# A transformer layer with mixture-of-experts on eight cores: nine row buffers for seven, reciprocals spread between row sums, six converted pieces per expert for two

## The chip, the cores and the metric

One Trainium2 chip, all 8 cores. Each core takes one batch element of 2048 rows and does the whole layer for it, with no traffic between the cores. The metric is the device time in microseconds of the slowest core.

## The reference

```python
# per batch element: x is [2048, 1024]
q, k, v = x@Wq+bq, x@Wk+bk, x@Wv+bv            # 16 heads of 64, rotary embedding on q and k
ctx = softmax(q k^T / 8 + causal mask) v
x = layernorm(x + ctx @ Wo + bo)
logits = relu(x @ Wr1 + br1) @ Wr2 + br2        # router, 8 experts, top 2
out = silu(x @ Ws1 + bs1) @ Ws2 + bs2           # shared expert, every row
for e in range(8):
    out += w[:, e] * (silu(x @ We1[e] + be1[e]) @ We2[e] + be2[e])   # w is 0 outside the top 2
x = layernorm(x + out)
```

The first matrices of the shared expert and of each expert are 1024 x 4096, the second 4096 x 1024, all float32 in memory; TensorE works on bfloat16.

## The kernel before

**Attention.** TensorE walks 320 steps (8 pairs of heads, 40 key tiles each). Between them it takes "fillers" from a list: the projections of the next pair, and in the last pair the output projection. A table (`GOAL`, `UAT`) says how many fillers are done by which step, and VectorE and POOL (GpSimd) walk the same table. Every fourth part of a pair (a window) ends with two copies out of PSUM (`window_end`, L1376 and L1377), four reciprocals of the row sums (`recip`, L1383) and one product on POOL that writes the context (`normalise_ctx`, L688). The last window has number 31.

**Output projection and first norm.** For each of 16 row tiles tt there are two units of eight matmuls (`O`, L995) and, two tiles later, eight transposes of the normed tile (`T`, L977). Units alternate between two PSUM banks, so a unit starts when the one before the last has been copied out. The path of a tile: SP loads the rows of x into one of seven float32 row buffers (`load_xb`, L514); POOL adds the bias bo (`add_bo`, L693); VectorE adds the two halves of the projection (L1332) and takes the statistics (L1306 to L1314); POOL makes the reciprocal deviation (`rstd`, L698 and L700). Then tiles 0 to 7 are normed by VectorE and cast by POOL, tiles 8 to 15 are done by ScalarE alone (L1251 the bfloat16 copy `x2b`, L1253 the float32 rows), which also copies their transposes out (L1245). SP stores both forms (L527 `x2d`, L530 `x2bd`). A row buffer is loaded again when its tile has been stored, so `load_xb(tt + 6)` follows the stores of tile tt. ScalarE's x2b has four buffers; tile tt waits for the store of tile tt - 4. Tiles 0 to 7 fall inside the attention, 8 to 15 behind it.

**The feed-forward part** is 31 blocks of 256 rows: blocks 0 to 4 the shared expert, 5 to 27 the experts, 28 to 30 the shared expert again. A block uses 16 weight pieces of 128 x 4096 in the order m = 0 to 15 of `ORD` (kind 1: first matrix, L1123; kind 2: second, L1141), each in an SBUF slot of its own. POOL fetches them:

- in the attention POOL converts pieces from float32 to bfloat16 in DRAM (`convert`, L643): all 16 of the shared expert into `cvs`, then `CONV_E` = two pieces (m = 11 and 14) of each expert into `cve`, one at five places in each pair, 32 in all;
- `fetch_shared` (L719) loads the shared pieces: number 0 in the last pair, 1 to 5 right behind the last context product, the rest behind the output projection, where slots 0 to 3 wait for the stores of the row buffers that lie in them;
- the router's result is scattered (`tld`, L815) during blocks 1 and 2, and SP reads the list back (`tls`, L557) near the end of block 3. Behind it POOL gathers the rows of the first expert block (`xrow`), waits for all conversions, and from then on gathers the weights (L835) piece by piece as the block before frees the slot. If the next block has the same expert, the index is out of bounds and nothing moves. Converted pieces are read as bfloat16 from `cve`, the others as float32.

All DMAs of POOL go through one queue in order of issue (q0 in the profile), those of SP through another (q1); both are served by the same 16 DMA engines.

## Time and profile before

| | us |
|---|---|
| runs | 2406.78, 2412.07, 2760.23 (median 2412.07) |
| profiled execution | 2416.68 |
| its span, slowest core (core 5) | 2415.1 |
| spans of cores 0 to 7 | 2399.7, 2385.2, 2404.5, 2389.7, 2402.2, 2415.1, 2413.4, 2397.2 |
| TensorE busy, core 5 | 2286.7 (95%) |

Stages on core 5: attention to 528 us, the output projection from there to 591, shared blocks from 591 to 897, experts to about 2180, the last shared blocks and the second norm to the end. The times of the profile are those of core 5 where nothing else is said; PEclk is the granted clock of TensorE, 1.00 being 2.4 GHz and 0.50 being 1.2 GHz.

### The profile page before, as it was taken

The page shows a single profiled execution, that of the slowest core. Times are in us where ns is not written, and L with a number is a line of the kernel's source. Part 1 is how long each engine was busy: PE and PEld are TensorE (multiplying, and loading weights), DVE is VectorE, ACT ScalarE, POOL GpSimd, SP SyncE. Part 2 cuts the span into 40 slices and gives each one's busy share as a digit, 9 for nine tenths or more (in the row PEclk, how much of TensorE's full clock was granted, in tenths as well). Part 3 has the DMA queues.
Part 4 walks back from the last instruction along what each step waited for, and adds up shares of the span by engine and source line. Part 5 has one row for each costly group of instructions (what it writes and reads, how often), then busy time and mean ns, then how long its engine had stood idle before and what let it go on. Part 6 is the DMA issues. An engine that isn't in the chain of part 4 may idle for free.

```text
span 2415.1 us, 42632 instructions; the slowest of 8 cores (2385.2 to 2415.1 us)
## 1 busy us (share of the span) xinstructions
PE 2286.7 (95%) x16148; PEld 1425.5 (59%) x16148; DVE 541.0 (22%) x851; ACT 826.5 (34%) x1368; POOL 862.6 (36%) x885
## 2 busy tenths in 40 slices
PE   6999999886999997999999999999999999999997
PEld 3444443333666665666666666666666666666664
DVE  2555665573121110000000000000000000000464
ACT  2566666634232221222222222222222222222222
POOL 4545454662013032333333333333333333331342
PEclk9999999998999999999999999999999999999999
DMA  9988788266602299999911197398951599917763
GB/s 166 134 108 106 104 112 127 62 183 227 202 1 36 52 150 185 178 180 171 197 51 39 47 178 162 71 174 183 177 139 42 106 195 178 202 52 266 257 227 122
DMA packets 110851, 334.95 MB, mean 139 GB/s; under 512 B 51776, under 2 KB 52160, under 8 KB 88640
## 3 DMA queue, kind: packets, MB, share of 16 engines
q0 software_dynamic: 78576, 255.91, 57.4%
q1 hardware_dynamic: 32080, 76.32, 9.7%
q8 instruction: 137, 2.24, 0.4%
q14 instruction: 58, 0.48, 0.1%
HBM read 917.65 MB, written 83.93 MB: 415 GB/s over the span
## 4 chain that ended last, share of the span: by engine, by line
PE 88%; DVE 3%; issue 3%; DMA 2%; another core or an unknown queue 2%; ACT 1%; POOL 1%; SPq 0%; DVEq 0%; POOLq 0%; ACTq 0%
PE pS L1141 35%; PE pP L1123 24%; PE pC L1123 12%; PE pP L959 4%; PE pC L1057 3%; PE pS L1027 3%; PE pM L1061 2%; PE pP L936 2%; PE pP L995 1%; DMA rows<-x 1%; DMA xst<-x 1%; DVE sumS L1383 1%; PE pM L1156 1%; PE pS L1039 1%
## 5 line engine op out<-in xcount | busy, mean ns | idle before, releaser
L1141 PE MATMUL pS<-wsl,hb 128*128 128x512 bf16 x3968 | 892.6, 379 | 18.1 <-DMA wsl<-w2r,iw 15.9
L1123 PE MATMUL pP<-xT,wsl 128*128 128x256 bf16 x5296 | 648.4, 274 | 13.9 <-DMA wsl<-w1r,iw 6.1
L1141 PEld LDWEIGHTS pS<-wsl,hb 128*128 128x128 bf16 x3968 | 387.6, 98 | 442.3 <-issue 21.7
L1123 PEld LDWEIGHTS pP<-xT,wsl 128*128 128x128 bf16 x5296 | 518.0, 98 | 100.0 <-issue 16.8
L1265 ACT ACTIVATE hb<-pP,b1e 128x256 bf16<-128x256 f32 x491 | 233.9, 476 | 649.4 <-PE pP L1123 643.7
L1237 ACT ACTIVATE et<-pS,cst 128x1024 bf16<-128x1024 f32 (+1 forms) x320 | 298.1, 985 | 169.6 <-PE pS L1039 86.5
L1123 PE MATMUL pC<-xT,wsl 128*128 128x256 bf16 x2640 | 344.6, 274 | 6.7 <-DMA wsl<-w1r,iw 5.2
L835 POOL DMA_INDIRECT wsl<-w1r,iw x161 | 159.1, 988 | 378.5 <-PE pP L1123 208.4
L1123 PEld LDWEIGHTS pC<-xT,wsl 128*128 128x128 bf16 x2640 | 258.8, 98 | 50.4 <-issue 7.9
L835 POOL DMA_INDIRECT wsl<-w2r,iw x161 | 159.1, 988 | 338.2 <-PE pS L1141 295.7
L1265 ACT ACTIVATE hb<-pC,b1e 128x256 bf16<-128x256 f32 x245 | 116.7, 476 | 335.4 <-PE pC L1123 333.0
L1594 DVE COPY xT<-pM 128x1024 bf16<-128x1024 bf16 x46 | 31.8, 692 | 862.7 <-PE pM L1156 862.7
L1265 ACT ACTIVATE hb<-pP,b1s 128x256 bf16<-128x256 f32 x171 | 80.9, 476 | 212.6 <-PE pP L1123 194.0
L1437 DVE SCALAR_TENSOR_TENSOR yev<-pS,b2e 128x512 f32<-128x512 f32 x92 | 59.3, 686 | 418.6 <-PE pS L1141 388.5
L959 PE MATMUL pP<-xT,wqk 128*128 128x512 bf16 x512 | 134.3, 383 | 13.9 <-DVE vbuf L1353 10.2
L673 POOL TENSOR_TENSOR qc<-qb,ropec_s 128x512 f32<-128x512 bf16 x64 | 74.2, 1160 | 141.3 <-DVE qb L1344 124.4
L1383 DVE RECIPROCAL sumS<-sumS 128x128 f32<-128x128 f32 x128 | 116.0, 930 | 1.9
L1057 PE MATMUL pC<-et,vbuf 128*64 128x512 bf16 (+3 forms) x640 | 114.3, 359 | 1.5 <-DVE ctxS L1377 1.0
L1061 PE MATMUL pM<-et,ones_b 128*64 128x512 bf16 (+3 forms) x640 | 108.8, 347 | 0.0
L682 POOL TENSOR_TENSOR qkr<-qc,tsn 128x512 bf16<-128x512 f32 x64 | 80.6, 1265 | 75.3 <-DVE tsn L1362 75.3
L1027 PE MATMUL pS<-qkr,qkr 64*128 64x512 bf16 (+3 forms) x640 | 92.4, 349 | 8.0 <-ACT et L1237 7.2
L835 POOL DMA_INDIRECT wsl<-cve,iwc x46 | 45.5, 988 | 128.4 <-PE pS L1141 56.2
(164 smaller groups left out, 1341.4 us busy)
## 6 DMA issues: line engine op xcount, KB each, us to landing
wsl<-cvs POOLq DMA_DIRECT2D x32, 1024.0 KB
ysd<-yev SPq DMA_DIRECT2D x46, 512.0 KB
cvs<-w1r POOLq DMA_DIRECT2D x8, 1024.0 KB, 16.0
cvs<-w2r POOLq DMA_DIRECT2D x8, 1024.0 KB, 16.5
cve<-w1r POOLq DMA_DIRECT2D x8, 1024.0 KB, 13.3
cve<-w2r POOLq DMA_DIRECT2D x8, 1024.0 KB, 12.9
rows<-x SPq DMA_DIRECT2D x16, 512.0 KB, 5.9
x2d<-rows SPq DMA_DIRECT2D x16, 512.0 KB, 4.1
```

The costliest lines, as they stand in the source:

```text
L673: pool.tensor_tensor(qc[i % 2][:, :], qb[i % 2][:, :], ropec[:, g * 512:(g + 1) * 512], ALU.mult).then_inc(qc_rdy, 1)
L682: pool.tensor_tensor(qkr[n][t % 2][:, g * 512:(g + 1) * 512], qc[i % 2][:, :], tsn[i % 2][:, :], ALU.add).then_inc(rope_rdy, 1)
L835: pool.indirect_dma_start(out=out, out_offset=None, in_=table, in_offset=bass.IndirectOffsetOnAxis(index.bitcast(U32), 0), element_offset= ...
L959: mm = pe.matmul(pP[u % 2][:, :], wqk[n][t % 2][:, k * 128:(k + 1) * 128], xT[:, k * S + g * 512:k * S + g * 512 + 512], start=(k == 0), s ...
L1027: mm = pe.matmul(pS[s % 2][:, 512 * h + c0:512 * h + 512], kr[64 * h:64 * h + 64, kt * 128:(kt + 1) * 128], qr[64 * h:64 * h + 64, 512 * w ...
L1057: pe.matmul(pC[64 * h:64 * h + 64, c0:512], vbuf[:, vcol:vcol + 64], e[:, 512 * h + c0:512 * h + 512], start=first, stop=last, tile_positi ...
L1061: mm = pe.matmul(pM[64 * h:64 * h + 64, c0:512], ones_b[:, 0:64], e[:, 512 * h + c0:512 * h + 512], start=first, stop=last, tile_position= ...
L1123: mm = pe.matmul(ring[q % 3][:, 0:256], w[:, c * 1024 + k * 128:c * 1024 + k * 128 + 128], xT[:, k * S + col0:k * S + col0 + 256], start=( ...
L1141: mm = pe.matmul(pS[t][:, nn * 512:nn * 512 + 512], h[:, kc * 256 + t * 128:kc * 256 + t * 128 + 128], w[:, kc * 1024 + nn * 512:kc * 1024 ...
L1237: act.activation(out=et[s % 4].rearrange("p (h c) -> p h c", h=2)[:, :, c0:512], in_=pS[s % 2].rearrange("p (h c) -> p h c", h=2)[:, :, c0 ...
L1265: act.activation(out=hb[(8 * n + i) % 3][:, c * 256:(c + 1) * 256], in_=ring[q % 3][:, 0:256], func=AF.Silu, bias=bias[:, 4 * i + c:4 * i ...
L1383: dve.reciprocal(sumS[W % 2][:, sl], sumS[W % 2][:, sl]).then_inc(rec_rdy, 1)
```

## The change

It has three parts.

1. **Row buffers.** Nine in place of seven. The two new ones lie where the attention's temporaries tsn and qc were. `load_xb(tt + 8)` follows the stores of tile tt, and `add_bo(tt + 7)` follows rstd of tile tt (before: tt + 5). Since other tiles now end in other buffers, two of the shared slots change places in `SLOTS`, and the waits for stored buffers ahead of the late shared pieces follow.
2. **The last window.** Its four reciprocals are put one each ahead of the next four row sums on VectorE, and its context product comes behind rstd of tile 9 on POOL. The shared pieces 2 to 5, which waited for the end of attention, come behind it too; piece 1 only waits for the last score and is issued first.
3. **Conversions.** Six pieces of each expert (m = 2, 5, 8, 10, 12, 15): 64 conversions in place of 32. Six places per pair in the attention take 42 of them; the other 22 are issued in the shared blocks 0 to 3, and the weight gathers wait for all as before.

```diff
-SLOTS = (5, 6, 7, 8, 9, 10, 11, 12, 13, 14, 15, 3, 0, 1, 2, 4)
+SLOTS = (5, 6, 7, 8, 9, 10, 11, 12, 13, 14, 15, 3, 2, 0, 1, 4)
-CONV_E = (11, 14)
+CONV_E = (2, 5, 8, 10, 12, 15)
+NR = 9
-BO_AT = {STEPS * 7 + 2 + 2 * tt: tt for tt in range(7)}
+BO_AT = {STEPS * 7 + 2 + 2 * tt: tt for tt in range(NR)}
+    rows += [at(f"rows{7 + i}", [128, D], F32, A0 + 18432 + 4096 * i) for i in range(2)]
         def load_xb(tt):
-            if tt >= 7:
-                sp.wait_ge(x2b_rdy, tt - 6)
-                sp.wait_ge(x2_st[tt % 7], 16 * (tt // 7))
+            if tt >= NR:
+                sp.wait_ge(x2b_rdy, tt - NR + 1)
+                sp.wait_ge(x2_st[tt % NR], 16 * (tt // NR))
...
-            if tt >= 1 and tt + 6 < NT:
-                load_xb(tt + 6)
+            if tt >= 1 and tt - 1 + NR < NT:
+                load_xb(tt - 1 + NR)
...
-            if j < 7 and l in (2, 9, 17, 25, 32):
+            if j < 7 and l in (2, 8, 14, 21, 28, 34):
                 convert(1)
...
-                            if tt + 5 >= 7:
-                                add_bo(tt + 5)
+                            if tt >= 2:
+                                add_bo(tt - 2 + NR)
...
-        normalise_ctx(31)
-        pool.wait_ge(av_mm, NSTEP)
-        for n in range(1, 6):
-            fetch_shared(n)
+        pool.wait_ge(sc_mm, NSTEP)
+        fetch_shared(1)
+        last_window = [31]
...
+                if tt >= 9 and last_window:
+                    normalise_ctx(last_window.pop())
+                    pool.wait_ge(av_mm, NSTEP)
+                    for n in range(2, 6):
+                        fetch_shared(n)
...
+        for n, i in ((0, 7), (1, 2)):
+            pool.wait_ge(h_mm, l1_unit(n, 4 * i + 3) + 1)
+            convert(3)
...
         for n, i in [(1, i) for i in range(5, 8)] + [(2, i) for i in range(8)]:
+            if i in (0, 4, 7):
+                convert(2)
...
         assert scattered == 32
+        for i in range(0, 8, 2):
+            pool.wait_ge(h_mm, l1_unit(3, 4 * i + 3) + 1)
+            convert(2)
         convert(len(conv_seq))
...
+                        elif j2 == 0:
+                            act.wait_ge(x2_st[7], 16)
...
-        while quarters:
-            recip(*quarters.pop(0))
         while norms:
             norm_x2(norms.pop(0)[1])
         while u < TAIL0 + len(TAIL_KIND):
+            if quarters and TAIL_KIND[u - TAIL0][0] == "O":
+                recip(*quarters.pop(0))
```

**POOL at the end of attention.** `wsl` with a number is a weight slot, `mv` the statistics of a tile (its two rows are rstd), `rows` a row buffer; before, from the last context product to rstd of tile 10:

```order
L688 TENSOR_TENSOR ctxT_74<-ctxS1_156,sumS1_154 128x512
L719 DMA wsl6_49<-cvs 128x4096
L719 DMA wsl7_50<-cvs 128x4096
L719 DMA wsl8_51<-cvs 128x4096
L719 DMA wsl9_52<-cvs 128x4096
L719 DMA wsl10_53<-cvs 128x4096
L698 TENSOR_TENSOR mv0_124<-mv0_124,cst_113 128x1
L700 TENSOR_SCALAR mv0_124<-mv0_124,cst_113 128x1
L693 TENSOR_TENSOR rows6_98<-rows6_98,bo_b_64 128x1024
L698 TENSOR_TENSOR mv1_125<-mv1_125,cst_113 128x1
L700 TENSOR_SCALAR mv1_125<-mv1_125,cst_113 128x1
L693 TENSOR_TENSOR rows0_92<-rows0_92,bo_b_64 128x1024
```

The same place now:

```order
L721 DMA wsl6_49<-cvs 128x4096
L700 TENSOR_TENSOR mv0_126<-mv0_126,cst_115 128x1
L702 TENSOR_SCALAR mv0_126<-mv0_126,cst_115 128x1
L695 TENSOR_TENSOR rows6_98<-rows6_98,bo_b_64 128x1024
L700 TENSOR_TENSOR mv1_127<-mv1_127,cst_115 128x1
L702 TENSOR_SCALAR mv1_127<-mv1_127,cst_115 128x1
L690 TENSOR_TENSOR ctxT_74<-ctxS1_158,sumS1_156 128x512
L721 DMA wsl7_50<-cvs 128x4096
L721 DMA wsl8_51<-cvs 128x4096
L721 DMA wsl9_52<-cvs 128x4096
L721 DMA wsl10_53<-cvs 128x4096
L700 TENSOR_TENSOR mv2_128<-mv2_128,cst_115 128x1
```

Before, five weight loads stand ahead of all of the tail, and behind rstd of tile 9 an add_bo (of tile 14, buffer 0) stands ahead of rstd of tile 10. Now one load stands ahead, the add_bo of tile 15 (buffer 6) is the last one, and four loads and the context product stand between rstd of tiles 9 and 10.

**VectorE behind the last window's copies,** before (L1332 is a row sum's half, L1317 the copy of a transpose):

```order
L1376 COPY sumS1_154<-pM 128x512
L1377 COPY ctxS1_156<-pC 128x512
L1383 RECIPROCAL sumS1_154<-sumS1_154 128x128 x4
L1332 SCALAR_TENSOR_TENSOR rows1_93<-pP0,rows1_93 128x512
L1332 SCALAR_TENSOR_TENSOR rows1_93<-pP1,rows1_93 128x512
```

The same place now:

```order
L1395 COPY sumS1_156<-pM 128x512
L1396 COPY ctxS1_158<-pC 128x512
L1402 RECIPROCAL sumS1_156<-sumS1_156 128x128
L1351 SCALAR_TENSOR_TENSOR rows8_100<-pP0,rows8_100 128x512
L1402 RECIPROCAL sumS1_156<-sumS1_156 128x128
L1351 SCALAR_TENSOR_TENSOR rows8_100<-pP1,rows8_100 128x512
```

The first half sum of tile 8 has one reciprocal ahead of it in place of four; the other two go ahead of the two halves of tile 9.

**POOL in the shared blocks,** from the last shared piece to the first gathers, before:

```order
L719 DMA wsl4_47<-cvs 128x4096
L815 DMA tld<-tokid_s_112,dst_i0_139 5888x1 x16
L815 DMA tld<-tokid_s_112,dst_i1_140 5888x1 x16
L835 DMA xrow0_171<-x2bd,tls_141 128x1024
L835 DMA xrow1_172<-x2bd,tls_141 128x1024
L835 DMA wsl5_48<-w1r,iw_145 128x4096
```

The last part of the same place now, behind all but two of the scatters:

```order
L828 DMA tld<-tokid_s_114,dst_i1_142 5888x1 x2
L645 DMA cve<-w2r 32x16384 x3
L645 DMA cve<-w1r 32x16384
L645 DMA cve<-w2r 32x16384 x4
L852 DMA xrow0_173<-x2bd,tls_143 128x1024
L852 DMA xrow1_174<-x2bd,tls_143 128x1024
L852 DMA wsl5_48<-w1r,iw_147 128x4096
```

Eight conversions stand between the last scatter and the first gather, all issued in block 3; fourteen more stand ahead of and among the scatters.

## Rows read from the trace of the kernel before

**Rows 1.** Waits of TensorE, core 5: engine, line, releaser: us, times, longest
```profile
PE pS L1141 <- DMA wsl<-w2r,iw: 15.9, 7, 3.7
PE pP L995 <- ACT xT L1245: 14.8, 2, 14.6
...
PE pP L1123 <- DMA wsl<-w1r,iw: 6.1, 4, 3.0
...
PE pC L1123 <- DMA wsl<-w1r,iw: 5.2, 2, 2.9
PE pP L977 <- DVE rows L1332: 4.4, 1, 4.4
```
**Rows 2.** Timeline of TensorE at the end of attention: start, us, what [idle before]
```profile
536.92 1.01 PE L977 MATMUL pP<-identb_s,x2b 128*128 128x128 bf16 x8 [4.43 <-DVE rows L1332]
...
570.02 1.86 PE L995 MATMUL pP<-wo_a,ctxT 128*128 128x512 bf16 x4 [14.58 <-ACT xT L1245]
...
584.90 1.03 PE L995 MATMUL pP<-wo_b,ctxT 128*128 128x512 bf16 x4
```
**Rows 3.** Chain that ended last, 545 to 566 us: start, us, what
```profile
545.22 17.67 DMA rows<-x
563.03 2.34 POOL rows L693
```
**Rows 4.** Timeline of VectorE behind the last window
```profile
532.74 3.39 DVE L1383 RECIPROCAL sumS<-sumS 128x128 f32<-128x128 f32 x4
536.04 1.22 DVE L1332 SCALAR_TENSOR_TENSOR rows<-pP,rows 128x512 f32<-128x512 f32 x2
```
**Rows 5.** Stretches: PE, PEld, DVE, ACT, POOL busy (x), PEclk, DMA share, GB/s
```profile
567.00:570.00 3.00, 0.00 (x0) 0.01 (x1) 0.00 (x0) 2.96 (x4) 2.54 (x3) 0.50 0.05 20
...
882.00:888.50 6.50, 6.50 (x46) 4.30 (x44) 0.01 (x1) 1.80 (x4) 2.59 (x3) 1.00 1.01 166
956.00:959.50 3.50, 1.49 (x14) 1.38 (x15) 0.00 (x0) 0.31 (x1) 0.99 (x1) 1.00 1.00 316
755.00:840.00 85.00, 85.00 (x579) 56.48 (x578) 5.95 (x8) 22.69 (x48) 11.04 (x12) 1.00 0.12 26
```
**Rows 6.** Chain that ended last, where the last pair of attention begins
```profile
460.37 10.94 DMA rows<-x
```
**Rows 7.** Timeline of TensorE: end of block 4, last weight piece of block 5
```profile
890.36 7.07 PE L1141 MATMUL pS<-wsl,hb 128*128 128x512 bf16 x32
...
968.79 3.61 PE L1141 MATMUL pS<-wsl,hb 128*128 128x512 bf16 x16 [3.67 <-DMA wsl<-w2r,iw]
```
**Rows 8.** Waits of TensorE from 1000 to 2300 us, core 5
```profile
PE pS L1141 <- DMA wsl<-w2r,iw: 8.0, 4, 3.0
PE pP L1123 <- DMA wsl<-w1r,iw: 4.0, 3, 3.0
PE pC L1123 <- DMA wsl<-w1r,iw: 2.3, 1, 2.3
```
**Rows 9.** The same waits, core 6
```profile
PE pP L1123 <- DMA wsl<-w1r,iw: 5.5, 3, 2.9
PE pS L1141 <- DMA wsl<-w2r,iw: 4.5, 4, 2.6
PE pC L1123 <- DMA wsl<-w1r,iw: 1.4, 1, 1.4
```
**Rows 10.** The same waits, core 7
```profile
PE pC L1123 <- DMA wsl<-w1r,iw: 3.2, 1, 3.2
```
**Rows 11.** DMA from 160 to 400 us: queue's packets, MB, share; issues, median landing
```profile
q0 software_dynamic: 2336, 25.17, 79.1%
...
cve<-w1r POOLq DMA_DIRECT2D x7, 1024.0 KB, 12.7
```
**Rows 12.** The readback of the list, tile tls: its issue, and its landing
```profile
L557 SPq DMA_DIRECT2D tls<-tld x1: 672/672/672, 841.2 to 841.2; - x1
...
DMA to landing us min/median/max: 10.5/10.5/10.5
```
**Rows 13.** Timeline of POOL: the first gather behind it
```profile
853.74 1.04 POOL L835 DMA_INDIRECT xrow<-x2bd,tls  x1 [73.90 <-issue]
```

More of the change, by code:

```diff
@@ L402, in build_nc @@
     ctx_rdy = sem("ctx_rdy")
-    xb_ld = [sem(f"xb_ld{i}") for i in range(7)]
+    xb_ld = [sem(f"xb_ld{i}") for i in range(NR)]
     xb_rdy = sem("xb_rdy")
@@ L411, in build_nc @@
     x2b_rdy = sem("x2b_rdy")
-    x2_st = [sem(f"x2_st{i}") for i in range(7)]
+    x2_st = [sem(f"x2_st{i}") for i in range(NR)]
     x2b_st = [sem(f"x2b_st{i}") for i in range(4)]
@@ L522, in _ @@
         sp.wait_ge(p_ev, UBASE[8])
-        for tt in range(3, 7):
+        for tt in range(3, NR):
             load_xb(tt)
@@ L543, in load_xr @@
                          in_=x2d[T * 128:(T + 1) * 128, :]).then_inc(xr_ld[T % 2], 16)
-        for i in range(7):
-            sp.wait_ge(x2_st[i], 16 * len(range(i, NT, 7)))
+        for i in range(NR):
+            sp.wait_ge(x2_st[i], 16 * len(range(i, NT, NR)))
         load_xr(0)
@@ L707, in cast_x2b @@
             pool.wait_ge(x2f_rdy, tt + 1)
-            pool.tensor_copy(x2b[tt % 4][:, :], rows[tt % 7][:, :]).then_inc(x2b_rdy, 1)
+            pool.tensor_copy(x2b[tt % 4][:, :], rows[tt % NR][:, :]).then_inc(x2b_rdy, 1)
         def fetch_shared(n):
@@ L777, in _ @@
                     cast_x2b(tt)
-                if 7 <= tt + 5 < NT:
-                    add_bo(tt + 5)
+                if 2 <= tt and tt - 2 + NR < NT:
+                    add_bo(tt - 2 + NR)
+                if tt >= 9 and last_window:
[3 more added lines that the diff above has]
+                        fetch_shared(n)
             u += 1
+        assert not last_window
         pool.wait_ge(p_mm, U_O[(15, 1)] + 1)
@@ L785, in _, with stored @@
         pool.wait_ge(xb_rdy, NT)
-        pool.wait_ge(x2_st[2], 16 * 2)
+        def stored(*bufs):
+            for i in bufs:
+                pool.wait_ge(x2_st[i], 16 * len(range(i, NT, NR)))
+        stored(2)
         fetch_shared(11)
-        pool.wait_ge(x2_st[3], 16 * 2)
-        pool.wait_ge(x2_st[4], 16 * 2)
+        stored(0, 1)
         fetch_shared(12)
-        pool.wait_ge(x2_st[5], 16 * 2)
-        pool.wait_ge(x2_st[6], 16 * 2)
+        stored(3, 4)
         fetch_shared(13)
-        pool.wait_ge(x2_st[0], 16 * 3)
-        pool.wait_ge(x2_st[1], 16 * 3)
+        stored(5, 6)
         fetch_shared(14)
@@ L1330, in unit @@
                     dve.wait_ge(xb_rdy, tt + 1)
-                half = rows[tt % 7][:, nn * 512:nn * 512 + 512]
+                half = rows[tt % NR][:, nn * 512:nn * 512 + 512]
                 dve.scalar_tensor_tensor(half, bank[:, :], 1.0, half, ALU.mult, ALU.add).then_inc(p_ev, 1)
@@ L1334, in unit @@
                     dve.wait_ge(p_ev, evac_count(u))
-                    stats(tt, two(rows[tt % 7]))
+                    stats(tt, two(rows[tt % NR]))
                 return
```

17 lines of the change are left out of this document (9 added, 8 removed).

## The prediction

> **What bounds the kernel.** I read the page's shares of busy time first, then the waits of TensorE, then the timeline around its long gaps. TensorE is busy 95% of the span, the other engines under 40%, so only its gaps and the stretches at half clock can be won. Of them the change touches three: 14.8 us in which the output projection waits for ScalarE's copy of a transpose, 4.4 us in which it waits for row sums on VectorE, and 15.9 + 6.1 + 5.2 = 27.2 us in which blocks wait for gathered weights [rows 1]. The reader should see that the first is one gap of 14.58 us [rows 2], and that ScalarE is not its cause: the chain goes back through POOL's add_bo at 563.0 to a load of x that took 17.67 us [rows 3]. That load was issued behind five weight loads of 1 MB. POOL stood at add_bo of tile 14, and rstd of tile 10, ready long before, was queued behind it on POOL; ScalarE waited for that rstd, and its copy of the transpose stood behind on ScalarE.
>
> **Part 1, row buffers, with the moved loads of part 2.** The load of tile 15 is now issued with the stores of tile 7, where before that of tile 13 stood, ahead of the weight loads 2 to 5. No add_bo is left behind tile 8. The gap of 14.58 us goes. So does the half clock behind it: the clock stood at 0.50 in the gap [rows 5], and four matmuls took 1.86 us against 1.03 later [rows 2]; five such groups up to full clock are about 1.8 us more. Together 16.4 us. What is late next is ScalarE's x2b of tile 13, which waits for the store of tile 9's x2b. The stores of tile 8 went out just ahead of 545.22 us [rows 3]; those of tile 9 follow a tile later less what part 2 gives, about 547.5, just as the four weight loads start. An SP transfer in such a burst took up to 17.67 us [rows 3], which would land it at 565. Tile 13 needs it at about 562: the second unit of tile 12 starts at 570.02 - 14.58 - 2 = 553.4, and a tile and a half on (7 us) plus 1.5 us for statistics and rstd is tile 13's x2b. Without the burst there is no wait. Bounds 0 and 4 us, I take 1, since the burst has 4 MB in place of 5.
>
> The Trainium skill (DMA: Bandwidth & Descriptors, Queues, rings and completion order) says that a DMA engine takes turns between its queues, a packet at a time. By that rule the store is through in some microseconds, and the 1 us is 0. The x load of 17.67 us [rows 3] shows that SP's queue came far behind here, so the row is kept.
>
> At the start of the last pair six loads of x are issued where four were, behind a conversion that may not be done. The last of the four landed 10.94 us after its issue [rows 6], and POOL needs only the first two early, for the add_bo's ahead of the context product that the first O unit waits for. Bounds 0 and 3 us, I take 1. The two further add_bo's (2.34 us each [rows 3]) come behind that product, in POOL's idle time.
>
> **Part 2, reciprocals.** Four took 3.39 us, and the two half sums behind them let TensorE go on after 4.43 us [rows 2, 4]. With one ahead of the first sum, that sum ends 2.5 us sooner. But the other three now stand among the sums of tiles 8 and 9, where VectorE has little room, and at worst all 3.39 us come back as short waits. The gain is between 4.4 - 3.4 = 1 and 4.4 us; I take 2, its clock included. The context product has its factors behind the second half sum of tile 9 and is needed three tiles later: nothing. The weight pieces 2 to 5 are on their way from 548 and need four times 3.3 us (the rate is below), and piece 2 is used two pieces into block 0, which begins past 570: nothing.
>
> The boundary gives 16.4 - 1 - 1 + 2 = 16.4 us on core 5.
>
> **Part 3, in the expert blocks.** A gathered float32 piece moves 1.049 MB (as bfloat16) at 166 GB/s, 6.3 us; a converted one at 316 GB/s, 3.3 us, both with the DMA engines full [rows 5]. Four more converted pieces save 12 us per set of 16.
>
> For the sets after the first, the gathers start when the block before frees slots, so the saving is against the waits: 8.0 + 4.0 + 2.3 = 14.3 us on core 5 [rows 8], 11.4 on core 6 [rows 9], 3.2 on core 7 [rows 10]. No set there was late by more than about 7 us in sum, and by position of the pieces at least 9 are saved at each from m = 8 on, so I count all, with about 1.5 us of half clock behind them on cores 5 and 6: 16, 13 and 4 us. The bounds are these and zero.
>
> The first set is different, since its start is not free. Block 4 ends at 897.3 and a piece takes 3.46 us (7.07 for two, 3.61 for one) [rows 7]. The last piece of block 5 was thus due at 897.3 + 15 x 3.46 + 0.9 (two groups of transposes, one of which took 1.01 us at the lower clock [rows 2]) = 950.1 and began at 968.8: 18.7 us late. With 12 us saved it would be 6.7 late. Against that stand the conversions.
>
> **Part 3, the conversions themselves.** From 160 to 400 us, 22 of them and some small loads moved 25.17 MB and took 79.1% of 240 us [rows 11], so 7.5 us per MB, 7.9 us each. They are 174 us of that time and the small loads 16, so six per pair in place of five make (174 x 1.2 + 16)/240 = 0.94. That still fits, and TensorE waits for none of it: nothing. In the shared blocks the engines are nearly idle (0.12 from 755 to 840 us [rows 5]), and 22 conversions are 174 us. Block 4 began 56.3 us (16 pieces and the transposes) ahead of 897.3, block 3 55.4 ahead of that at 785.6, block 2 at 730. The last twelve are issued in twos behind pieces 6 and 12 of block 2 and 0, 3, 7 and 11 of block 3: at 754, 775, 789, 799, 813 and 827 us (times of before). From 775 on the queue hardly runs dry: ten times 7.9 us, to 854, and SP's stores and loads in between make it about 858. Before, the list is issued at 841.2, lands 10.5 us later [rows 12], and the first gather is issued at 853.7 [rows 13]. The weight gathers wait for all conversions and would start about 4 us later, the rows of x (needed at about 865) just in time. So the first set gains 12 - 4 = 8 us. Bounds: 12 if the conversions are done in time, -3 if each takes 9.2 us, since every 0.1 us is 1 us on ten. Core 7 waited less in its first set, so I take 4 there.
>
> The Trainium skill (HBM Reference, Specifications (TRN2)) gives a core of a pair about 358 GB/s when both stream. A conversion reads 2.1 MB and writes 1.05, an estimate of 8.8 us by that page, against 7.9 of the row; ten would end 9 us later and the first set would lose 1 us in place of gaining 8.
>
> **The sum,** against the profiled execution (2416.68, its span 2415.1): core 5: 16.4 + 8 + 16 = 40 us, to 2375; core 6 the same with 13: 37, to 2376; core 7, whose long gap was shorter by 2 us: 14.4 + 4 + 4 = 22, to 2375. The slowest is 2376, and 1.6 us around it make 2377.6. The median of the runs shown, 2412.07, is 4.6 below the profiled execution; I place the time between, at 2375, which is 1.5% below the median.
>
> **Rivals.**
> (a) The first set is free as well: the conversions end before the list is back, and the store of tile 9 is in time. For it: the engines are idle from 755 to 840. Against it: ten conversions lie back to back there. Core 7 has least to win, so the slowest core ends some 8 us lower: 2367, or 2363 where its first set too is rid of all waits.
> (b) The conversions run longer beside scatters, stores and the neighbour core, and the first gathers start 15 to 20 us late. For it: 12.7 us from issue to landing [rows 11]. Against it: two are in flight at a time, and the queue's share gives 7.9. Price: 11 to 16 us more than above: 2390. By the 8.8 us of the Trainium skill (HBM Reference, Specifications (TRN2)) it would be 2384.
> (c) The gap at the boundary is replaced: the stores of x2b land after the whole burst, for tiles 13 and 14. Price 4 to 10 us: 2383.
> (d) The change does not do what it says, the part of the weights: the waits remain because SP's stores and x gathers set the pace, not the pieces. Against it: the engines' share is 1.00 to 1.01 in the set [rows 5], and the pieces are what fills it. Price 16 us and the 8: 2399.
> (e) Slower than before: in the shared blocks, beside scatters and stores, a conversion takes as long as its landing, 12.7 us [rows 11] or more. Then ten end at 775 + 127 = 902, the first gathers start 48 us late, and TensorE loses 36 of them net of the 12 saved. The boundary and the later sets give back 16.4 + 16, so it is slower than before from about 12.3 us each, 2420 at 12.7, and 2% slower at 17. Against it: in attention, where 22 went through in 240 us, five of 12.7 us would not have fit in a pair.
>
> **Chances.** The forecast 0.60, (a) 0.12, (b) 0.12, (c) 0.07, (d) 0.05, (e) 0.04. The range of 2360 to 2394 takes in (a), (b) and (c). Over 2% is about what a measurement of this kernel can tell from no change, and 2% faster is 2364: half of (a) and some spread of the forecast, 0.12. Slower by over 2% is (e) in its strong form and what nobody thought of, 0.03. The rest, 0.85, is within 2%.
>
> **What would show it.** Right: no gap above 3 us on TensorE between attention and block 0, the load of tile 15 landing within 7 us, a wait of about 2 us where 4.43 stood; no add_bo behind tile 8; in block 5 waits of 8 to 12 us in sum, and under 2 us in all later sets; the first weight gather about 4 us later from block 4's start than before. Wrong: the DMA share near 1 up to the first gather and POOL waiting long past the list's landing (b, e); x2b of tile 13 late (c); waits in block 7 as before (d). A wait of over 5 us for the context at the first O unit would mean that the x loads were mis-sized.

## The result, and the profile after

The changed kernel takes 2514.56 us (median of 4 runs, 2509.72 the fastest) against 2410.94 of the kernel before on the same chip: a ratio of 1.0436, 95% interval 1.0407 to 1.0464. It is 4.4% slower. The forecast was 2375 us, and even the rival on the slow side stopped at 2420. In some executions the cores of one die show a lower granted clock and take longer (here one of four on either side, 2826.16 and 2760.23 us): medians in this document are of all runs, ratios of the others alone.

The waits of TensorE on core 0, the slowest of the changed kernel (engine, line, releaser: us in total, times, longest):

```profile
PE pM L1173 <- DMA xrow<-x2bd,tls: 55.6, 2, 52.3
PE pP L1012 <- POOL ctxT L690: 49.2, 1, 49.2
PE pS L1158 <- DVE yev L1456: 24.2, 2, 15.2
...
PE pP L994 <- DVE rows L1351: 2.0, 1, 2.0
PE pS L1158 <- DMA wsl<-w2r,iw: 1.8, 1, 1.8
...
PE pP L1140 <- DMA wsl<-w1r,iw: 1.5, 1, 1.5
...
PE pP L1012 <- ACT xT L1262: 0.4, 2, 0.2
```

Set against [rows 1], all that the change was to remove is gone: the 14.8 us for ScalarE's copy are 0.4, the 4.4 for the row sums 2.0, the 27.2 for gathered weights 3.3. Three waits that were not there stand in their place, 129 us in sum.

**The first stall** stands where the last pair of attention begins. GpSimd's timeline there, and the row of TensorE that it holds up (start, us, what [idle before]):

```profile
473.88 2.34 POOL L695 TENSOR_TENSOR rows<-rows,bo_b 128x1024 f32<-128x1024 f32 x1 [12.62 <-DMA rows<-x]
504.26 2.34 POOL L695 TENSOR_TENSOR rows<-rows,bo_b 128x1024 f32<-128x1024 f32 x1 [28.04 <-DMA rows<-x]
506.56 1.26 POOL L690 TENSOR_TENSOR ctxT<-ctxS,sumS 128x512 bf16<-128x512 f32 x1
513.20 2.34 POOL L695 TENSOR_TENSOR rows<-rows,bo_b 128x1024 f32<-128x1024 f32 x1 [5.38 <-DMA rows<-x]
515.75 2.34 POOL L695 TENSOR_TENSOR rows<-rows,bo_b 128x1024 f32<-128x1024 f32 x1 [0.21 <-DMA rows<-x]
518.04 1.26 POOL L690 TENSOR_TENSOR ctxT<-ctxS,sumS 128x512 bf16<-128x512 f32 x1
...
519.94 1.49 PE L1012 MATMUL pP<-wo_a,ctxT 128*128 128x512 bf16 x3 [49.21 <-POOL ctxT L690]
```

The wait is named after the context product, and the one that ends it is the second, at 518.04. It takes 1.26 us and was only queued: it stood on GpSimd behind four add_bo that waited 46.3 us in sum for rows of x, on which the product does not depend. The page gives 45.9 us as the median from issue to landing of these x loads. The reason is in the DMA view from 160 to 400 us:

```profile
q0 software_dynamic: 2423, 27.23, 99.9%
...
cve<-w1r POOLq DMA_DIRECT2D x4, 1024.0 KB, 40.9
```

[Rows 11] had 25.17 MB and 79.1% there, 12.7 us to landing. Queue 0 is now never empty, and it moves its MB in 8.8 us (240 x 0.999 / 27.23) where it took 7.5 on core 5 before. So a conversion (1.05 MB as bfloat16) costs 9.2 us, and a piece lands 40.9 us behind its issue, the time of some four others.

How the two queues share the engines is seen while the readback of the token list (some 5,900 elements, 23 KB) stands on SyncE's queue 1. The changed kernel from 900 to 970 us, and from 970 to 978 (packets, MB, share):

```profile
q0 software_dynamic: 340, 7.47, 93.8%
q1 hardware_dynamic: 339, 1.12, 5.8%
...
q1 hardware_dynamic: 5967, 0.36, 51.6%
```

As long as queue 0 has conversions, each queue moves the same number of packets, 340 and 339. One of a conversion's data is 32 KB, one of an x load 4 KB, one of the list a few bytes. Queue 1 gets through thousands only when queue 0 has run dry. At the last pair it is the same: from 480 to 485 us queue 0 moves 20 packets with 0.49 MB and queue 1 21 with 0.09, and the x loads end when the conversions do.

**The second and third** lie in the shared blocks. Stretches (PE, PEld, DVE, ACT, POOL busy (x), PEclk, DMA share, GB/s), to be read beside the 0.12 of [rows 5]:

```profile
480.00:520.00 40.00, 0.06 (x1) 0.20 (x3) 0.00 (x0) 0.00 (x0) 10.15 (x6) 0.50 0.92 170
...
640.00:720.00 80.00, 77.17 (x528) 49.44 (x536) 12.24 (x30) 26.86 (x48) 3.49 (x7) 1.00 0.82 170
720.00:800.00 80.00, 73.45 (x493) 49.43 (x503) 10.89 (x36) 20.10 (x44) 28.73 (x31) 0.98 0.84 81
800.00:880.00 80.00, 62.83 (x418) 41.91 (x425) 6.25 (x7) 16.82 (x36) 11.45 (x17) 0.89 1.01 92
880.00:960.00 80.00, 40.31 (x249) 25.33 (x253) 3.80 (x5) 9.47 (x20) 0.47 (x1) 0.78 1.01 118
```

And the list's readback (tile tls: its issue, its landing), with the gather that waits for it on GpSimd and TensorE's first transposes of block 4:

```profile
L559 SPq DMA_DIRECT2D tls<-tld x1: 376/376/376, 899.5 to 899.5; - x1
...
DMA to landing us min/median/max: 78.3/78.3/78.3
...
979.61 1.08 POOL L852 DMA_INDIRECT xrow<-x2bd,tls  x1 [99.14 <-issue]
...
984.71 1.01 PE L1173 MATMUL pM<-identb_s,xrow 128*128 128x128 bf16 x8 [52.27 <-DMA xrow<-x2bd,tls]
```

In [rows 12] the same 23 KB landed in 10.5 us, and the gather of [rows 13] went out at 853.74. Here the readback is issued 58 us later and takes 68 us more, since eight conversions are in flight beside it: the last of them, issued at 880.0, landed 95.5 us later, at 975.5, and the readback at 977.8. What SyncE waited for ahead of the readback:

```profile
SPq L558 <- DMA tld<-tokid_s,dst_i: 3.3, 1, 3.3
```

So of the 58 us only 3.3 are a wait for the scatters of the list. SyncE itself came to that point at 896, behind a store of block 3, and the blocks were late by then: by the first stall and by the waits for yev. The scatters had no room either. The last was issued at 813.1 and they were all in only just ahead of 899.5, so an earlier block 3 alone would have won little.

**Where the 102 us are.** A view of one line gives its first and last start on a core. From three such lines (the first matmul of the shared blocks, the first transposes of gathered rows, the last first-layer matmul) I took the mean over the eight cores; the same lines serve for all the runs below (for e5 cores 0 to 3 alone). A row is of one execution, and the runs are from several chips, on which the median of the kernel before lies between 2410.94 and 2420.84 us. The six kernels with five conversions per pair as whole DMAs begin block 0 at 574.6 to 577.0, so a difference of 2 us in that column says little:

| kernel | block 0 begins | blocks 0 to 3 take | block 4 begins | from there to the last |
|---|---|---|---|---|
| before | 590.1 | 273.8 | 863.9 | 1514.3 |
| changed | 619.5 | 359.8 | 979.3 | 1500.9 |
| e1, two pieces | 576.1 | 276.0 | 852.1 | 1518.9 |
| e12, reciprocals back | 577.0 | 276.9 | 853.9 | 1522.6 |
| e2, six pieces alone | 642.7 | 369.0 | 1011.7 | 1501.9 |
| e3, five per pair | 574.6 | 423.4 | 997.9 | 1501.1 |
| e4, halves | 613.3 | 371.9 | 985.2 | 1502.5 |
| e5, two converted, six gathered | 574.6 | 272.7 | 847.4 | 1494.8 |
| e6, six per pair, blocks free | 609.5 | 275.4 | 884.9 | 1494.5 |
| e7, four pieces | 575.8 | 310.7 | 886.6 | 1496.4 |
| e8, three pieces | 574.9 | 275.2 | 850.1 | 1505.9 |
| e9, four pieces, halves | 579.5 | 270.6 | 850.2 | 1502.1 |
| e10, four pieces, quarters | 580.0 | 273.4 | 853.4 | 1502.3 |
| e11, three pieces, halves | 578.6 | 275.6 | 854.2 | 1506.2 |
| e13, last eight left out | 621.2 | 293.0 | 914.2 | 1492.8 |
| e14, last eight after x | 619.2 | 294.0 | 913.2 | 1570.0 |
| e15, five pieces, halves | 575.4 | 332.1 | 907.5 | 1502.7 |

Changed against before: 29.4 us lost up to block 0, 86.0 in the shared blocks, 13.4 won behind them: 102 us.

### The profile page after: what moved, and what is told of

Same layout as the page of the kernel before. It is cut to its first block, busy times and chain, and to the rows that moved or that the text cites. A ratio compares the mean times of both kernels' runs of the same rounds, so it can differ in the third digit from the quotient of the medians.

```text
span 2508.2 us, 42392 instructions; the slowest of 8 cores (2495.3 to 2508.2 us)
## 1 busy us (share of the span) xinstructions
PE 2269.8 (90%) x15867; PEld 1426.6 (57%) x16148; DVE 541.7 (22%) x851; ACT 822.6 (33%) x1368; POOL 879.2 (35%) x917
## 3 DMA queue, kind: packets, MB, share of 16 engines
q0 software_dynamic: 80112, 289.47, 65.4%
## 4 chain that ended last, share of the span: by engine, by line
PE 80%; another core or an unknown queue 6%; issue 6%; DVE 4%; ACT 1%; DMA 1%; POOL 1%; DVEq 0%; POOLq 0%; ACTq 0%
PE pS L1158 32%; PE pP L1140 22%; PE pC L1140 11%; PE pP L976 4%; PE pC L1074 3%; PE pS L1044 2%; PE pM L1078 2%; PE pP L953 2%; PE pP L1012 1%; DMA xst<-x 1%; PE pM L1173 1%; DVE sumS L1402 1%; PE pS L1056 1%; ACT et L1254 1%
## 5 line engine op out<-in xcount | busy, mean ns | idle before, releaser
L1158 PE MATMUL pS<-wsl,hb 128*128 128x512 bf16 x3751 | 872.5, 381 | 40.2 <-DVE yev L1456 24.2
L852 POOL DMA_INDIRECT wsl<-cve,iwc x138 | 136.4, 989 | 260.6 <-PE pS L1158 176.8
L976 PE MATMUL pP<-xT,wqk 128*128 128x512 bf16 x481 | 127.4, 383 | 19.8 <-DVE vbuf L1372 11.3
L852 POOL DMA_INDIRECT wsl<-w2r,iw x69 | 68.2, 988 | 165.4 <-PE pS L1158 164.1
## 6 DMA issues: line engine op xcount, KB each, us to landing
cve<-w2r POOLq DMA_DIRECT2D x40, 1024.0 KB, 47.1
rows<-x SPq DMA_DIRECT2D x16, 512.0 KB, 45.9
```

The costliest lines, as they stand in the source:

```text
L852: pool.indirect_dma_start(out=out, out_offset=None, in_=table, in_offset=bass.IndirectOffsetOnAxis(index.bitcast(U32), 0), element_offset= ...
L976: mm = pe.matmul(pP[u % 2][:, :], wqk[n][t % 2][:, k * 128:(k + 1) * 128], xT[:, k * S + g * 512:k * S + g * 512 + 512], start=(k == 0), s ...
L1158: mm = pe.matmul(pS[t][:, nn * 512:nn * 512 + 512], h[:, kc * 256 + t * 128:kc * 256 + t * 128 + 128], w[:, kc * 1024 + nn * 512:kc * 1024 ...
```

## The experiments

Where a ratio is given it is against the kernel before on the same chip. Other times are of one run each.

**Which part loses: e1 and e2.** e1 takes the changed kernel back to two pieces and the old places; e2 is the kernel before with part 3 alone (six pieces, six places per pair, 22 in the blocks).

```diff
-CONV_E = (2, 5, 8, 10, 12, 15)
+CONV_E = (11, 14)
-            if j < 7 and l in (2, 8, 14, 21, 28, 34):
+            if j < 7 and l in (2, 9, 17, 25, 32):
```

> The changed kernel with its nine row buffers and its reciprocals between the row sums, but two pieces per expert converted and at the old five places per pair (32 conversions, none in the shared blocks). Theory (the conversions carry the whole loss, the other two parts did what was predicted): the 14.58 us gap at the end of attention is gone, nothing else moves, so 14 to 16 us below the kernel before, 2394 to 2398 us, with the wait of GpSimd for its x rows under 2 us and the wait for the first gathered x rows as before. Rival (nine row loads instead of seven share in the stall of 49.2 us that opens the last pair): a wait of at least 10 us stays at the last pair and the time is 2405 us or more.

> The kernel before with the six pieces alone: six conversions per pair, 22 more in the shared blocks, seven row buffers, reciprocals after the row sums. Theory: every new loss is the conversions', so it keeps the gap of 14.6 us and has the stalls of 49 us at the last pair, 52 us at block 4 and 24 us for yev beside it: 2514.6 + 15 = 2530 us (2520 to 2540). Rival (the two added row loads are queued ahead and make the stall at the last pair longer): that stall is below 30 us here, and the time 2510 us or less.

e1: ratio 0.9951, 0.9926 to 0.9975, median 2409.74 against 2418.75. The stall at the last pair is 2.7 us and block 0 begins 14.0 us earlier than before, as expected; in the table the end is only 7.2 us earlier. On core 1, the slowest:

```profile
PE pS L1158 <- DMA wsl<-w2r,iw: 23.3, 11, 3.4
...
PE pC L1140 <- DMA wsl<-w1r,iw: 6.1, 3, 2.9
```

By the table 2.2 us are given back in the blocks and 4.6 behind them, where the waits for weights are, but its two rows need not be from one chip. The ratio compares on one chip, and it makes the gain 12 us, with an interval of 6 to 18, in which the 14 us lie. The 2394 to 2398 us were missed, on a chip where the kernel before has a median of 2418.75. The rival (the nine row loads) is wrong too. e2 took 2547.55 us, some 8 more than the upper end of what was expected. It has the same waits (53.0 for ctxT, 54.8 and 3.1 for gathered rows, 37.0 for yev) with the 14.3 for ScalarE beside them. Part 3 alone makes the loss, with seven row buffers as with nine.

**The first stall: e3 and e4.** e3 has five places per pair and moves the seven conversions left over to the end of block 0; e4 issues each conversion as two DMAs of half the columns.

```diff
-            if j < 7 and l in (2, 8, 14, 21, 28, 34):
+            if j < 7 and l in (2, 9, 17, 25, 32):
...
-            convert(3)
+            convert(10 if n == 0 else 3)
```

```diff
+                for h in range(2):
+                    pool.dma_start(out=dst[c0:c0 + 128, 2048 * h:2048 * h + 2048],
+                                   in_=src[r0:r0 + 128, 2048 * h:2048 * h + 2048]
```

> The changed kernel with five conversions per pair instead of six (35 in attention) and the seven left over moved to the end of block 0, 29 in the shared blocks in all. Theory (a conversion costs 9.4 us of the sixteen engines when they follow on each other, so six with the small loads need over the 55.6 us of a pair and are late at the last pair, five need some 52 us and are not): the stall of 49.2 us at the last pair falls below 12 us, that at block 4 stays at 50 to 75 us, and the time is 2465 to 2490 us. Rival (what starves the loads is the size of a conversion's packets beside small ones, whatever the backlog): the stall keeps over 30 us, and the time is 2495 to 2540 us.

> The changed kernel with every conversion issued as two DMAs of half the columns: the same bytes at the same places, in packets of half the size. Theory A (backlog of bytes: the ring is full, whatever its packets): GpSimd's wait for x rows at the last pair and the wait for the gathered x rows of block 4 both stay within 10 us of 49 and 52 us, and the time is 2500 to 2530 us. Theory B (a load of 4 KB packets on SyncE's ring waits behind one conversion packet for each packet of its own): the x row loads land in half the time, the stall at the last pair falls below 25 us and the waits for yev below 12 us, while the gathered x rows of block 4, on the conversions' own ring, are as late as before: 2465 to 2485 us.

e3, core 6:

```profile
PE pS L1158 <- DVE yev L1456: 93.2, 3, 66.5
PE pM L1173 <- DMA xrow<-x2bd,tls: 57.9, 2, 54.6
...
PE pP L1012 <- POOL ctxT L690: 3.4, 1, 3.4
```

The stall of 49 us is gone to 3.4, so it is the sixth conversion per pair that makes it. The time missed the expectation by over 40 us: 2533.97. The seven conversions did not vanish, they came down on the blocks (423.4 us in place of 359.8). e4, core 6:

```profile
PE pM L1176 <- DMA xrow<-x2bd,tls: 108.0, 2, 104.4
PE pP L997 <- DVE rows L1354: 24.8, 2, 22.8
...
PE pP L1015 <- POOL ctxT L693: 11.9, 1, 11.9
```

The packets here are an eighth of the size, not half. A whole conversion is one run of memory and moves as 32 packets of 32 KB (the conversions' DMAs have the shape 32x16384). Half the columns is 128 runs of 4 KB, so 256 packets. In this run queue 0 moves 95472 packets in all, where the changed kernel's moves 80112, and the bytes are the same. While the readback waits, from 910 to 980 us:

```profile
q0 software_dynamic: 1997, 7.26, 97.9%
q1 hardware_dynamic: 1846, 0.01, 3.3%
```

Neither theory is whole. The x loads land sooner (20.2 us by the page, from 45.9), the stall is 11.9 + 22.8 us in place of 49.2, and no wait for yev is left: packet size sets how long a load on SyncE's queue takes. It does not help the readback, which took 78.7 us: 1846 turns are more than 339 and still far from the list's 5,900, so it comes in behind the last conversion as before. It was also issued only at 909.1, 41.6 us of that spent on waiting for the scatters. The time, 2525.7 us, is theory A's: what TensorE ran ahead in blocks 1 and 2, it waits for at block 4.

**What the six pieces are worth, and the two backlogs apart: e5 and e6.** Both gather six bf16 pieces per set but convert fewer, and read those several times. e5 converts two (32 conversions, none in the blocks), e6 three at six places per pair (40, none in the blocks). They leave out 32 and 24 conversions, and the pieces not converted are replaced by others, so they do not compute the layer and serve for their times alone.

```diff
-NCV = len(CONV_E)
+NCV = 2
...
-                           CONV_E.index(m) * 128 * 4096, 8 * NCV * 128 - 1)
+                           CONV_E.index(m) % NCV * 128 * 4096, 8 * NCV * 128 - 1)
```

> The changed kernel, but only the first two of the six pieces per expert are converted, at the old five places per pair (32 conversions, none in the shared blocks); the gathers of the other four read these two again, so each weight set still takes six pieces of bf16, and the kernel leaves 32 conversions out. Theory (the mechanism of the later sets is right and only the conversions are dear): the weight sets take about 90 to 94 us each as in the changed kernel, no stall over 12 us is left, TensorE waits under 6 us for weights where the run with two pieces alone waited 10 to 33 us, so 15 to 25 us below that run: 2383 to 2393 us. Rival (the sets of the changed kernel were quick only because its blocks started late, behind the stalls): the waits for weights come back to over 12 us and the time is 2398 us or more.

> As the run before it, but three of the six pieces are converted and at six places per pair (40 conversions, all in attention; 24 are left out, and none stands in the shared blocks). Theory (two backlogs, apart from each other): the stall at the last pair stays at 25 to 50 us, since the fortieth conversion still ends near 489 us, while the waits for gathered x rows at block 4 and for yev fall below 5 us: 2410 to 2435 us. Rival (the stall at the last pair is the lead of the late blocks as well, so that they shift together): with the blocks free, over 20 us of wait for x rows or yev remain.

e5 took 2378.08 us, somewhat better than expected. Cores 0 to 3 wait 0.4 to 5.3 us for weights. From block 4 on it is 25.2 us shorter than e1 on the same four cores. e6 took 2413.76, as expected. Core 2 has one long gap (TensorE), and the waits of its blocks beside it:

```profile
512.60 1.86 PE L1012 MATMUL pP<-wo_a,ctxT 128*128 128x512 bf16 x4 [35.22 <-POOL ctxT L690]
...
PE pM L1173 <- DMA xrow<-x2bd,tls: 3.3, 1, 3.3
PE pS L1158 <- DMA wsl<-w2r,iw: 2.9, 1, 2.9
```

Blocks 0 to 3 take 275.4 us as in e1. The two backlogs are separate: 35 us in attention are there with the blocks free, and in e3 the reverse.

**How many fit: e7 and e8.** Four and three pieces, five places per pair (48 and 40 conversions), 13 and 5 in the shared blocks, none in block 3.

```diff
+CONV_E = (2, 6, 10, 14)
...
-            convert(3)
+            convert(5 if n == 0 else 4)
```

> The changed kernel with four pieces per expert (48 conversions): five per pair in attention, five at the end of block 0, four early in block 1, two and two in blocks 1 and 2, none in block 3. Theory (the ring can take some 13 conversions between 630 and 800 us, where it was 0.09 to 0.4 busy, but not 22 up to 975 us): no stall over 12 us, a weight set takes some 98 us, waits for weights of 5 to 12 us, 2390 to 2402 us. Rival (every conversion in the blocks delays the stores and row loads of SyncE beside it): waits for yev or gathered rows of over 15 us and 2412 us or more.

> The changed kernel with three pieces per expert (40 conversions: five per pair in attention, three at the end of block 0, two early in block 1). Theory: no stall, a weight set takes some 101 us, waits for weights of 8 to 20 us, 2394 to 2404 us, at or a little above the run with four pieces. Rival (as of the run with four pieces): 2410 us or more.

e7: ratio 0.9993, 0.9978 to 1.0008; no change, so the expectation was missed and its rival holds. e8: 0.9883, 0.9857 to 0.9909, 1.2% faster than before (e1, without the added pieces, 0.5%), 2389.87 us in the profiled execution, a few below what was expected. What holds e7 back is 43.5 us of wait for yev, and VectorE's timeline names its cause:

```profile
742.26 1.22 DVE L1444 TENSOR_TENSOR x2row<-x2row,bs2b 128x1024 f32<-128x1024 f32 x1 [33.36 <-DMA x2row<-x2d]
796.72 1.23 DVE L1444 TENSOR_TENSOR x2row<-x2row,bs2b 128x1024 f32<-128x1024 f32 x1 [51.71 <-DMA x2row<-x2d]
```

What it waits for is a load of 512 KB on SyncE's queue, with thirteen conversions in a row beside it.

**Packets: e9, e10, e11.** e7 in halves (packets of 4 KB) and in quarters (2 KB), e8 in halves, with the edit of e4.

> The run with four pieces, with every conversion issued as two DMAs of half the columns. There TensorE waited 43.5 us for yev, because loads of x2 rows on SyncE's queue took up to 52 us beside thirteen conversions that followed on each other from 630 to 788 us. Theory (a load on the other queue is served packet by packet in turn with the conversions, so the size of their packets sets how long it takes; and with four pieces there is room for the conversions to end later): the wait for yev falls below 15 us, the gathered x rows are not late by over 5 us, and the time is 2385 to 2402 us. Rival (it is the bytes ahead that the load waits for): yev still waits 30 us or more and the time is 2410 us or more.

> The same with four DMAs of a quarter of the columns each. Theory (turns by packet): the waits for yev fall again, below 5 us, at 2383 to 2400 us. Rival (bytes): as with halves, within 5 us of it and with the same waits.

> The run with three pieces, with every conversion as two DMAs of half the columns. Theory: with forty conversions and five of them in the blocks nothing waited for SyncE's loads, so smaller packets have nothing to give: within 4 us of the run with three pieces, 2386 to 2396 us. Rival (the half packets serve the conversions themselves better or worse): over 5 us away on either side.

e9: ratio 0.9873, 0.9818 to 0.9928, median 2381.41 us, a little better than expected. From 600 to 1000 us the loads of x2 rows took 29.3 us in the median and 43.6 at the longest, where e7's took 47.1 and 103.7, and no wait for yev over 2 us stands in the list of core 7:

```profile
PE pM L1176 <- DMA xrow<-x2bd,tls: 3.8, 1, 3.8
...
PE pP L1143 <- DMA wsl<-w1r,iw: 3.1, 1, 3.1
PE pS L1161 <- DMA wsl<-w2r,iw: 3.0, 2, 1.7
```

e10 ran 2393.97 us in the profiled execution; no wait for yev there either, but not the further gain that was expected. e11: 0.9911, 0.9878 to 0.9943, against e8's 0.9883 with intervals that overlap; some 5 us more than e8, at the edge of what was expected. With three pieces halves give nothing. e9 and e11 begin block 0 3.7 us later than e7 and e8, but e15, in halves too, does not; the cause was not looked for by a run.

**The reciprocals: e12.** e1 with the four reciprocals ahead of the row sums again.

> The run with two pieces alone, with the last context tile's four reciprocals put back ahead of the first row sum, so that of the three parts only the row buffers stand. Theory (as predicted, the buffers give 14 us and the reciprocals 1 to 4.4 us): the wait for VectorE's row sums is 4.4 us again where it was 2.0, no gap over 5 us stands at the end of attention, and block 0 begins 1.5 to 3 us later than in the run with two pieces (its first matmul on a core mean of 577.5 to 579 us, against 576.1 there and 590.1 before). Rival (the reciprocals are what the buffers need to gain anything): a gap of over 8 us stands and block 0 begins at 584 us or later.

The wait for the row sums is 4.4 us again (2.0 in e1) on core 0, no gap stands, and block 0 begins 0.9 us later, less than expected. That is inside the 2.4 us by which such rows differ, so it fixes the reciprocals' part only as small. The rival is wrong: the buffers alone give 13.1 us of about 14.

**The wait at block 4: e13, e14, e15.** e13 converts five of six pieces (`NCV = 5`, the edit of e5), so that of the changed kernel's conversions just the last eight, those of block 3, are left out, and the sixth piece reads the first (so it too serves for its times alone). e14 has all of them, the last eight behind the first x gathers. e15 is e9 with five pieces.

```diff
         gather_x(0, 1)
+        convert(len(conv_seq))
         pool.wait_ge(cve_done, 16 * 8 * NCV)
```

> The changed kernel with five of the six pieces per expert converted, the gathers of the sixth reading the first again: 56 conversions, the same 42 in attention and the same 14 up to block 2, and only the eight of block 3 left out. Theory (the 23 KB readback of the token list, issued at 899.5 us and landed 78.3 us later, stood on SyncE's queue behind the eight conversions of block 3, and the first gather of x rows waits for it): the readback lands within 15 us, the wait of 52.3 us for gathered x rows falls below 5 us, while the stall of 49 us at the last pair and the waits for yev stay: 2455 to 2472 us. Rival (the rows are late because the scatters of the list or the stores of x2b are, whatever comes behind them): over 30 us of that wait stay and the time is 2485 us or more.

> The changed kernel with the eight conversions of block 3 issued behind the readback and the first two gathers of x rows, ahead of the wait for all conversions. Theory (the ring has no room for them in either place, so order alone only moves the wait): the x rows are on time (a wait below 5 us), the eight take some 75 us from about 912 us and TensorE waits 50 to 75 us for the first gathered weights instead: 2500 to 2530 us. Rival (the loss is the order of the list behind the conversions, and beside block 3's weights in their slots there is time for them): the sum of both waits falls below 35 us and the time is 2490 us or less.

> Five pieces per expert, 56 conversions as two DMAs of half the columns each: five per pair in attention, eight at the end of block 0, seven early in block 1 and six up to the end of block 2. Theory (21 conversions of 9.5 to 10 us need 200 to 210 us from 630 us, to 835 to 845 us, where the readback of the list is issued at 828 us, and with four pieces hardly a weight is waited for any more): it gains nothing over four pieces, the readback or a scatter is late by 5 to 25 us: 2385 to 2405 us. Rival (every piece more is worth its 3 us per weight set, at five as well): 2378 us or less.

e13, tile tls, and what stays of the long waits:

```profile
L559 SPq DMA_DIRECT2D tls<-tld x1: 669/669/669, 893.7 to 893.7; - x1
...
DMA to landing us min/median/max: 11.3/11.3/11.3
...
PE pP L1012 <- POOL ctxT L690: 46.6, 1, 46.6
...
PE pS L1158 <- DVE yev L1456: 9.1, 1, 9.1
```

The readback, issued within 6 us of the time it had, lands in 11.3 us in place of 78.3, and no wait for gathered rows of block 4 is left. The time, 2434.28 us, is 20 under what was expected: blocks 0 to 3 are 66.8 us shorter, more than the wait of 52.3, as the waits for yev (9.1 us in place of 24.2) and the half clock (a mean clock of 0.98 in place of 0.97) have shrunk too. e14, core 1:

```profile
PE pP L1136 <- DMA wsl<-w1r,iw: 55.6, 2, 55.1
...
PE pM L1169 <- DMA xrow<-x2bd,tls: 7.5, 2, 6.8
```

The wait has moved from the rows to the weights, 2516.32 us, nothing gained, as expected. e15: ratio 1.0125, 1.0083 to 1.0167, some 38 us over the expectation. Its readback is issued at 901.9 us (828.5 in e9) and lands in 5.8: 21 conversions on queue 0 held the scatters, for which SyncE waited 76.7 us, and TensorE waited 67.7 us for the gathered rows. So the room in the shared blocks ends between 13 and 21 conversions in halves.

## Why the prediction was wrong

**Right: parts 1 and 2.** 16.4 us were forecast for the boundary; 14.0 came (e1). The reciprocals gave 0.9 where I had 2, which the spread of such rows does not tell apart. Nothing of it was the danger I named in (c).

**Right: what converted pieces are worth.** With the first set and the later ones I had 24, 21 and 8 us on the three cores worked out. e5, which has the six pieces without their price, is 25.2 us shorter from block 4 on than e1 and 16.4 shorter than before, each on cores 0 to 3, and at 2378.08 us it is 3 us from the forecast of 2375. The forecast was thus of a kernel whose added conversions are free.

**Wrong, first: "so six per pair in place of five make (174 x 1.2 + 16)/240 = 0.94. That still fits".** The 7.9 us per conversion were the price on one core. The same view of core 0, in the trace of before:

```profile
q0 software_dynamic: 2342, 25.36, 92.7%
```

That is 8.8 us per MB, 9.2 per conversion, against 7.5 per MB on core 5, for the same 22 conversions; the eight cores of that one trace lie between 7.2 and 8.8. The share leaves idle time out, so it is not the gaps in the queue that make the figure low. What made conversions cheaper on some cores is not shown. In the changed kernel all eight cores are at 8.7 to 8.8 us per MB. By it 6 x 9.2 = 55.2, and the small loads (16 of 240 us, 3.7 of a pair) make 58.9 in a pair of 55.6. The queue falls back by some 3 us at every pair, and the lag shows nowhere in TensorE while nothing needs the queue. When the rows of x are wanted, the queue is still full to about 505 us, and the x loads get one 4 KB packet for each of 32 KB: a stall of 49.2 us, priced at 1 (bounds 0 to 3). It cost 43.4 us up to block 0 (619.5 less 576.1).

By the 358 GB/s that the Trainium skill (HBM Reference, Specifications (TRN2)) gives for a core of a pair, a conversion is an estimated 8.8 us; the measured 9.2 is 342 GB/s over the 3.15 MB read and written. By this estimate six per pair come to 56.5 us, over the 55.6 as well. I had used it on the ten conversions of the blocks and not on the pair, where it spoke against the change.

**Wrong, second: what stands on the other queue.** I took SyncE's transfers as an addition of 4 us to a queue of conversions. They are small, but what waits for them is not. x loads, loads of x2 rows and the readback of the list took 45.9, up to 77.6 and 78.3 us beside conversions. The two queues move packet for packet (340 and 339), so what counts is a transfer's number of packets and the size of those it takes turns with. e4 and e9 show that conversions in packets of 4 KB shorten the 512 KB loads, with the same bytes; the readback, with its 5,900 packets, has to wait for the last conversion either way (78.3 and 78.7).

The Trainium skill (DMA: Bandwidth & Descriptors, Queues, rings and completion order) says that an engine takes turns between its queues by packet. The traces agree, by the 340 and 339 packets. I had used the rule only as a reason for a short wait; against packets as large as a conversion's the turn is what costs: the longest x2row load falls from 103.7 to 43.6 us from e7 to e9.

**Wrong, third: "to 854, and SP's stores and loads in between make it about 858".** I set only the last ten conversions against an empty queue. The queue was not empty, the blocks ran late, and the scatters of the list share queue 0 with the conversions ahead of them and came in just ahead of 899.5, when the readback was issued; it then stood beside the last eight for 78.3 us. The chain is conversions, scatters, readback, gather, and rival (e) had the right place and kind but only the conversions in it: 36 us of loss, where blocks 0 to 3 lost 86.0. Of this 66.8 go with the last eight (e13). Rival (e) also kept the boundary's 16.4 as given, which the first stall took.

**What it comes to.** The part that was worked out with care (pieces, sets, gap) is right to some us. The conversions, entered as nothing in attention and as 4 us in the blocks, stand behind the three waits of 129 us. A budget of the stretch between two dates would have shown it. The kernel before, core 5, from the end of the weight fetches on:

```profile
640.00:720.00 80.00, 77.38 (x530) 49.09 (x529) 17.16 (x58) 27.89 (x50) 5.62 (x6) 1.00 0.09 27
720.00:800.00 80.00, 76.03 (x519) 51.48 (x518) 9.87 (x12) 20.52 (x44) 25.21 (x27) 0.98 0.33 53
800.00:880.00 80.00, 79.80 (x557) 53.65 (x555) 4.40 (x6) 20.85 (x44) 13.96 (x14) 1.00 0.42 70
```

Free are 0.91 and 0.67 of 80 us and all of the 41 from 800 to the readback at 841.2 (share 0.00 there), 167 us in all. 22 conversions at 9.2 us want 202, e15's 21 want 193, the 13 of e7 and e9 want 120. With 22 and 21 the list came late, with 13 it did not. The budget is not the whole of it: e7 fits and still lost 36.9 us in the blocks to slow loads beside its large packets, e9 none. The stretch of 0.12 from 755 to 840 us, on which I leaned [rows 5], begins behind the fuller part of the window with 0.33. The changed kernel, e3, e4 and e14 all have the 64 conversions, placed or cut in four ways, and all end at 2510 to 2534 us: order moves the wait, and only fewer conversions took it away.

## What to carry to other kernels

A background transfer is free only up to the slack of the queue between two dates, counted at the rate that is measured with every core's queue full, and not at that of one core in one trace. Add up all that the queue must do before the next item that someone waits for, small ones behind it and on the other queues included; when the sum is near the stretch, cut the number first (with the other two parts, the kernel with three pieces is 1.2% faster and the one with six 4.4% slower) and the size of the packets second (with four pieces it is 1.3% faster in halves, and no faster with whole conversions). A transfer of many small packets gains nothing by the second: it has to be issued ahead of the large ones (e14: 11.7 us). And read a wait's name as the last in a row: "ctxT" was the loads of x that the add_bo's ahead of it on GpSimd waited for.

## What the runs showed that was not expected

- A readback of 23 KB took 76.5 to 78.8 us beside the last eight conversions (the changed kernel, e2, e3, e4), and 10.5 to 11.7 where none was in flight (before, e8, e13, e14); in the other kernels, with none in block 3, 5.8 to 12.7.
- Cutting a DMA's columns in two made its packets eight times smaller, since the whole rows had been one run of memory.
- Quarters in place of halves brought nothing more that one run could show (2393.97 against e9's 2380.56 to 2400.2). From whole to halves the loads beside the conversions had become quicker.
- Whether the whole of the boundary's gain reaches the end is open. In the table e1 begins block 4 11.8 us earlier than before and ends 7.2 us earlier; its ratio says 12 us, with an interval of 6 to 18. With six pieces that cost nothing (e5) the run took 2378.08 us, where the kernel before had a median of 2420.84 on that chip.
